# Embedding pairs in quads: both halves of a product on the same partitions, and GpSimd adding half of them

**Trace summary.** The page is one execution under the profiler, slowest core; times in us unless marked ns, Lnnn a source line. Parts: engine busy times, 40 slices in busy tenths (PEclk is TensorE's granted clock), DMA queues, the critical chain, the costliest instruction groups (busy, mean ns, idle before and its releaser), DMA issues.

```text
span 359.4 us, 4510 instructions
## 1 busy us (share of the span) xinstructions
PE 343.5 (96%) x1824; PEld 117.6 (33%) x1824; DVE 249.4 (69%) x243; ACT 22.1 (6%) x35; POOL 139.4 (39%) x154
## 2 busy tenths in 40 slices
PE   0799998999999999999999999999999999999997
PEld 0233332333332333333333333333333332333342
DVE  2384977687879787878888788787878979870000
ACT  1011000000000000000000000000000000000032
POOL 6777777777777777772343500000000000000000
DMA  6972222222233239322131220212000000000000
GB/s 167 256 215 63 83 57 58 83 60 84 55 86 63 80 96 308 88 55 75 40 78 45 71 60 29 60 30 60 29 0 2 0 2 0 0 3 0 0 2 0
DMA packets 14399, 22.87 MB, mean 64 GB/s; under 512 B 3750, under 2 KB 3878, under 8 KB 14379
## 3 DMA queue, kind: packets, MB, share of 16 engines
q1 hardware_dynamic: 9770, 17.86, 16.5%
q0 software_dynamic: 4608, 4.73, 6.2%
HBM read 22.57 MB, written 0.00 MB: 63 GB/s over the span
## 4 chain that ended last, share of the span: by engine, by line
PE 80%; POOL 13%; issue 4%; DMA 1%; DVE 1%; ACT 0%; DVEq 0%
PE ps_t L408 45%; PE ps_z L420 24%; POOL rows L273 13%; PE ps_t L446 5%; PE ps_e L388 2%; PE ps_t L464 2%; PE ps_e L446 2%; DVE prod L355 1%; DMA rows<-in_tbl,ids_sb 1%; DMA ids_sb<-in_ids_t 1%; PE ps_t L470 1%; ACT y_sb L316 0%; DVEq L350 0%
## 5 line engine op out<-in xcount | busy, mean ns | idle before, releaser
L355 DVE TENSOR_TENSOR prod<-ps_t,E 128x1024 f32<-128x1024 f32 x200 | 231.7, 1216 | 60.1 <-PE ps_t L408 58.9
L408 PE MATMUL ps_t<-E,w_sb 64*128 64x512 f32 x800 | 189.2, 606 | 0.2
L273 POOL DMA_INDIRECT rows<-in_tbl,ids_sb x144 | 138.4, 961 | 63.9 <-issue 43.0
L408 PEld LDWEIGHTS ps_t<-E,w_sb 64*128 64x128 f32 x800 | 69.5, 186 | 109.7 <-issue 80.0
L420 PE MATMUL ps_z<-prod,halves 128*32 128x512 f32 x800 | 96.4, 598 | 0.0
L420 PEld LDWEIGHTS ps_z<-prod,halves 128*32 128x32 f32 x800 | 20.8, 109 | 68.0 <-DVE prod L355 34.9
L288 ACT ACTIVATE E<-ps_e 128x512 f32<-128x512 f32 x18 | 10.8, 598 | 231.7 <-PE ps_e L388 209.7
L338 DVE TENSOR_SCALAR prod<-prod,first_row_f 125x512 f32<-125x512 int32 x38 | 16.5, 495 | 11.8 <-PE ps_e L379 5.8
L379 PE MATMUL ps_e<-prod 125*64 125x512 f32 x40 | 12.8, 728 | 11.2 <-DMA prod<-in_tbl 11.2
L446 PE MATMUL ps_t<-z,w_sb 128*128 128x512 f32 (+1 forms) x42 | 18.7, 597 | 0.0
L388 PE MATMUL ps_e<-ident,rows 128*128 128x128 f32 x68 | 11.1, 286 | 2.3 <-DMA rows<-in_tbl,ids_sb 2.3
(11 more groups left out here) (22 smaller groups left out, 12.6 us busy)
## 6 DMA issues: line engine op xcount, KB each, us to landing
w_sb<-in_w_units SPq DMA_DIRECT2D x50, 256.0 KB, 2.6
rows<-in_tbl,ids_sb POOLq DMA_INDIRECT x144, 2.5
w_sb<-in_w SPq DMA_DIRECT2D x7, 256.0 KB
prod<-in_ids_by_field SPq DMA_DIRECT2D x2, 512.0 KB, 9.0
prod<-in_tbl SPq DMA_DIRECT2D x3, 312.5 KB
w_sb<-in_w SPq DMA_DIRECT2D x1, 512.0 KB
prod<-in_tbl SPq DMA_DIRECT2D x1, 250.0 KB
ids_sb<-in_ids_t SPq DMA_DIRECT2D x1, 80.0 KB, 1.8
```

The source lines that it names most:

```text
L273: pool.indirect_dma_start(rows[:, g % G_RING, b, f * DIM:(f + 1) * DIM], None, tables[2 * k + f], bass.IndirectOffsetOnAxis(ap=ids_sb[:, c ...
L355: dve.tensor_tensor(prod[:, slot, 2 * s:2 * s + 2, :], ps_t[:, (2 * n + s) % STEPS, :, :], multiplier, ALU.mult).then_inc(product_ready, 1)
L408: last = pe.matmul(ps_t[:, step % STEPS, j, :], w_sb[at:at + DIM, m % W_RING, col:col + P], E[at:at + DIM, i // 2, :], start=True, stop=True)
```

**Timings so far.**

| what | before |
|---|---|
| median time | 361.19 us |
| profiled execution, its time / its span | 361.39 / 359.4 us |
| TensorE busy, granted clock | 343.5 us (96%), 1.0 |
| VectorE busy (of it 200 multiplies) | 249.4 us (231.7 us) |
| GpSimd busy (of it 144 gathers) | 139.4 us (138.4 us) |
| product matmuls, 800 records | 189.2 us |
| reduction matmuls, 800 records | 96.4 us |
| chain that ended last | PE 80%, POOL 13%, issue 4% |

**Computes.**

```python
e = jnp.stack([tbl_0[ids[:, 0]], tbl_1[ids[:, 1]], ..., tbl_39[ids[:, 39]]], axis=1)  # 512 x 40 x 64
vi, vj = e[:, i_idx, :], e[:, j_idx, :]              # all pairs i < j
viW = jnp.einsum('bpd,pde->bpe', vi, W)              # W: 780 x 64 x 64
z = jnp.einsum('bpe,bpe->bp', viW, vj)
h = jnp.concatenate([z, dense_ctx], axis=1)          # 512 x 796
h = jnp.maximum(h @ W_top1 + b_top1, 0.0)            # 512
h = jnp.maximum(h @ W_top2 + b_top2, 0.0)            # 256
y = h @ W_top3
```

**Modification.** A group of partners is now a quad: four partner fields, 32 dimensions of each, fill 128 partitions. Step 0 of a group makes dimensions 0 to 31 of four pairs for each of the two fields, step 1 makes dimensions 32 to 63 of the same pairs. For that, ScalarE issues four DMAs per field pair that copy `E` into `E4` (quad, half, samples). The 0/1 matrix (`quads`) now sums 32 partitions, and the two halves add up in `ps_z` by two rounds of matmuls; both groups of a couple are reduced together, in four strips at once. The 10 own-pairs groups (`M` is None) keep the old layout. In every second couple from group 20 on, GpSimd adds half 1 to half 0 in place (128x1024, 37 groups), and the second round is left out for these groups. Reductions come four groups later than before (LAG 7), `prod` has 8 slots instead of 4, `E` is a ring of 6, gathers are issued up to 12 groups ahead of need, and the tail's order is adapted. The order of the groups is new: two own-pairs groups go first.

```diff
+ADDED = [n for n, (_, M) in enumerate(GROUPS) if M is not None and n >= 20 and n // 2 % 2 == 1]
...
-    groups.insert(3, groups.pop(0))
+    first = [(KP - 4, None), (KP - 2, None)]
+    return first + [g for g in groups if g not in first]
...
+            def add_halves(n):
+                pool.wait_ge(product_ready, 2 * n + 2)
+                pool.tensor_tensor(prod[:, n % P_RING, 0, :, :], prod[:, n % P_RING, 0, :, :],
+                                   prod[:, n % P_RING, 1, :, :], ALU.add).then_inc(halves_added, 1)
...
-            for u in range(LOOKED_UP, KP):
-                gather(u)
+            u = LOOKED_UP
+            for n in range(NG):
+                while u < KP and first_group(u) <= n + GATHER_LEAD:
+                    gather(u)
+                    u += 1
+                if n in ADDED:
+                    add_halves(n)
...
-                act.activation(E[:, KP - 1 - u, :], e_bank[u], ACT.Copy).then_inc(e_copied, 1)
+                if u >= E_RING:
+                    act.wait_ge(product_ready, 2 * last_group(u - E_RING) + 2)
+                    act.wait_ge(e4_placed[u - E_RING], 64)
+                act.activation(E[:, slot_of(k), :], e_bank[u], ACT.Copy).then_inc(e_copied, 1)
+                if k < 2:
+                    return
+                act.wait_ge(e_copied, place(u) + 1)
+                for f in range(2):
+                    for h in range(2):
+                        to, of = (2 * (k % 2) + f) * HALF, f * DIM + h * HALF
+                        act.dma_start(E4[to:to + HALF, k // 2, h, :], E[of:of + HALF, slot_of(k), :]).then_inc(
+                            e4_placed[u], 16)
...
                 for s in range(2):
+                    if M is not None:
+                        multiplier = E4[:, M, s, None, :].to_broadcast([P, 2, BATCH])
...
-            def reduce(n):
-                pe.wait_ge(product_ready, 2 * n + 2)
...
-                for b in range(BLOCKS):
-                    last = pe.matmul(ps_z[32 * b:32 * b + 32, :], halves[:, at:at + 32],
-                                     prod[:, n % P_RING, b, :], start=(q == 0),
...
+            def reduce_two(n):
...
+                for g in (n, n + 1):
+                    pe.wait_ge(product_ready, 2 * g + 2)
+                    if g in ADDED:
+                        pe.wait_ge(halves_added, ADDED.index(g) + 1)
+                for s in range(2):
+                    for g in (n, n + 1):
+                        if s == 1 and g in ADDED:
+                            continue
...
+                        for j in range(2):
+                            to = 32 * (2 * (g % 2) + j)
+                            last = pe.matmul(ps_z[to:to + 32, :], ones, prod[:, g % P_RING, s, j, :],
...
-                    if at > 1 and at % 2 == 1:
-                        reduce(at - 3)
-                        reduce(at - 2)
+                    if at >= LAG and at % 2 == 1:
+                        reduce_two(at - LAG)
...
-            sum_h1(0, 0, CHUNKS - 1)
-            reduce(NG - 2)
-            for m in range(1, 3):
-                sum_h1(m, 0, CHUNKS - 1)
-            reduce(NG - 1)
+            reduce_two(NG - 6)
...
+            sum_h1(0, 0, CHUNKS - 2)
+            reduce_two(NG - 4)
+            sum_h1(0, CHUNKS - 2, CHUNKS - 1)
+            pe.wait_ge(product_ready, 2 * NG - 2)
+            sum_h1(1, 0, CHUNKS - 1)
+            reduce_two(NG - 2)
```

More of the change, by code:

```diff
@@ L34 @@
 DIM = 64
+HALF = DIM // 2
 DENSE = 16
@@ L37 @@
 KP = FIELDS // 2
-SP_ = KP // 2
+QUADS = FIELDS // 4
 H1, H2 = 512, 256
@@ L46 @@
 G_RING = 4
+E_RING = 6
 W_RING = 12
-P_RING = 4
+P_RING = 8
 STEPS = 3
+LAG = 7
+AHEAD = 1
+GATHER_LEAD = 12
+PARAMS_AT = 12
 def pair(i, j):
@@ L61, in plan_groups @@
     for k in reversed(range(KP)):
-        for M in range(k // 2 + 1, SP_):
-            groups.append((k, [(i, (pair(i, 2 * m), pair(i, 2 * m + 1)), m)
-                               for m in (2 * M, 2 * M + 1) for i in (2 * k, 2 * k + 1)]))
+        groups += [(k, M) for M in range(k // 2 + 1, QUADS)]
         if k % 2 == 0:
[L67 to L70, removed]
-    groups.insert(3, groups.pop(0))
-    return groups
+            groups.append((k, None))
+    first = [(KP - 4, None), (KP - 2, None)]
+    return first + [g for g in groups if g not in first]
 GROUPS = plan_groups()
@@ L81, with pairs_of, last_group @@
 DENSE_AT = 32 * (BLOCKS - 1) + LAST_ROWS
-AHEAD = 1
-PARAMS_AT = 12
+ADDED = [n for n, (_, M) in enumerate(GROUPS) if M is not None and n >= 20 and n // 2 % 2 == 1]
 def arrival(k):
     return KP - 1 - k
+def pairs_of(n):
+    k, M = GROUPS[n]
+    return [[k, k], [k, k]] if M is not None else [[k + 1, k], [k, k]]
 def first_group(u):
     return next((n for n, (k, _) in enumerate(GROUPS) if arrival(k) >= u), NG)
+def last_group(u):
+    return max(n for n in range(NG) for ks in pairs_of(n) for k in ks if arrival(k) == u)
 SPLIT_FIRST = (0, 2, 3, 1)
@@ L104, in place, with slot_of @@
     return SPLIT_FIRST.index(u) if u < FIRST else u
+def slot_of(k):
+    return arrival(k) % E_RING
 def order():
@@ L139, in tower_kernel @@
         first_row_f = sb("first_row_f", [P, len(looked_up)])
-        halves = sb("halves", [P, 2 * (2 * PER_CHUNK - 1)])
+        halves = sb("halves", [P, 62])
+        quads = sb("quads", [P, 60])
         rows = sb("rows", [P, G_RING, BT, 2 * DIM])
-        E = sb("E", [P, KP, BATCH])
+        E = sb("E", [P, E_RING, BATCH])
+        E4 = sb("E4", [P, QUADS, 2, BATCH])
         w_sb = sb("w_sb", [P, W_RING, BLOCKS * P])
-        prod = sb("prod", [P, P_RING, BLOCKS, BATCH])
-        scratch = prod[:].rearrange("p a b n -> p (a b n)")
+        prod = sb("prod", [P, P_RING, 2, 2, BATCH])
+        scratch = prod[:].rearrange("p a s b n -> p (a s b n)")
         small, at = {}, 0
@@ L187, in tower_kernel @@
         ident_ready = sem("ident_ready")
-        halves_zeroed = sem("halves_zeroed")
-        halves_ready = sem("halves_ready")
+        sums_zeroed = sem("sums_zeroed")
+        sums_ready = sem("sums_ready")
         rows_loaded = [sem(f"rows_loaded{i}") for i in range(G_RING)]
@@ L192, in tower_kernel @@
         e_copied = sem("e_copied")
+        e4_placed = [sem(f"e4_placed{u}") for u in range(KP)]
         w_loaded = [sem(f"w_loaded{i}") for i in range(W_RING)]
@@ L195, in tower_kernel @@
         product_ready = sem("product_ready")
-        group_reduced = sem("group_reduced")
+        halves_added = sem("halves_added")
+        two_reduced = sem("two_reduced")
         z_copied = sem("z_copied")
@@ L283, in copy_fields @@
             def copy_fields(u):
+                k = KP - 1 - u
                 if u < LOOKED_UP:
@@ L287, in copy_fields @@
                     act.wait_ge(transposed, u - LOOKED_UP + 1)
-                act.activation(E[:, KP - 1 - u, :], e_bank[u], ACT.Copy).then_inc(e_copied, 1)
-            def copy_z(c):
[L291 to L297, removed]
+                if u >= E_RING:
[10 more added lines that the diff above has]
+                            e4_placed[u], 16)
+            def copy_z(c):
+                act.wait_ge(two_reduced, PER_CHUNK // 2 * (c + 1))
+                act.activation(z[:, c, :], ps_z[:], ACT.Copy).then_inc(z_copied, 1)
             for u in SPLIT_FIRST:
@@ L304, in _ @@
                         copy_fields(at)
-                elif at % 2 == 1 and (at - 1) % PER_CHUNK == 0 and at > 1:
-                    copy_z(at // PER_CHUNK - 1)
-            copy_z(CHUNKS - 1)
+                elif at % 2 == 1 and at > LAG and (at - LAG + 2) % PER_CHUNK == 0:
+                    copy_z((at - LAG) // PER_CHUNK)
+            copy_z(CHUNKS - 2)
+            act.wait_ge(two_reduced, NU)
+            top = 32 * (BLOCKS - 1)
+            act.activation(z[0:top, CHUNKS - 1, :], ps_z[0:top, :], ACT.Copy).then_inc(z_copied, 1)
             act.wait_ge(params_loaded, 16 * (CHUNKS + 5))
@@ L319, in _ @@
         def _(dve):
[L320 to L324, removed]
+            dve.memset(halves[:], 0.0).then_inc(sums_zeroed, 1)
+            dve.memset(quads[:], 0.0).then_inc(sums_zeroed, 1)
+            dve.wait_ge(sums_zeroed, 2)
+            for h in range(2):
+                dve.memset(halves[h * DIM:(h + 1) * DIM, 30 + h:31 + h], 1.0).then_inc(sums_ready, 1)
+            for t in range(4):
+                dve.memset(quads[t * HALF:(t + 1) * HALF, 28 + t:29 + t], 1.0).then_inc(sums_ready, 1)
             dve.wait_ge(first_row_ready, len(looked_up))
@@ L342, in multiply @@
             def multiply(n):
-                slot = n % P_RING
+                k, M = GROUPS[n]
                 if n >= P_RING:
-                    dve.wait_ge(group_reduced, n - P_RING + 1)
-                blocks = GROUPS[n][1]
-                for s in range(2):
-                    m0, m1 = blocks[2 * s][2], blocks[2 * s + 1][2]
-                    dve.wait_ge(e_copied, max(place(arrival(m)) for m in (m0, m1)) + 1)
-                    dve.wait_ge(step_done, 2 * n + s + 1)
```

(114 more changed lines are left out.)

**After the run.** The kernel now needs 3.3% less time.

The changed kernel takes 349.35 us (median of 4 runs, 349.04 to 349.95), the kernel before on the same chip 361.36 us: a ratio of 0.9671 (95% interval 0.965 to 0.9691), 12.0 us less. The profiled execution has a span of 346.9 us, 12.5 us less than before.

The account below looks back on a forecast made before the run. The prediction took TensorE to bound the kernel, busy 49.94 of 50 us. From 361.2 us it took 14.6 us of left-out rounds and added 3.7 us for late reductions: 350.3, say 350.5 us, range 347 to 355.

Parts of the forecast that it names:

- 17 x 0.86 = 14.6: TensorE from group 22 on: 20 couples with added halves, less three holding an own-pairs group, save 14.6 us.
- What a round is worth: TensorE's reduction of a couple: sixteen records took 1.92 us, eight 1.06 us, so one round of matmuls is 0.86 us.
- two matmuls side by side take as long as four: TensorE's reduction in couples with an own-pairs group: the second round stays, so three of 20 couples save nothing.
- That TensorE keeps the pace: Loop after the change: two couples need about 10.1 us of TensorE against 9.3 us of VectorE.
- What is given back: Reductions starting four groups later leave two couples undone while TensorE waits for gathers: 2 x 1.85 = 3.7 us paid later.
- the wait ahead of group 8: TensorE at the start: it already waited 1.13 us at 57.50 for gathered rows; the deferred reductions become idle time there.
- The sum: Whole kernel: 361.2 - 14.6 + 3.7 = 350.3, say 350.5 us.
- The copies into the quad layout: DMA copies of E into E4, behind other work: should cost under 1 us.
- That the adds are hidden: GpSimd's 37 adds, 2 to 3 us each expected, with six groups of slack before a sum is read.
- The 3.6 us of the prediction: GpSimd from group 22 to the end: 215 us, gathers take 80, so 37 adds stay hidden up to about 3.6 us each.
- The strongest way to slower: GpSimd's adds hold up VectorE's multiplies on SBUF, 37 x 2.3 = 85 us more, ending near 385 us; slower overall 0.09.
- the 45 us free: VectorE's spare time, some 45 us, against the 85 us that held-up multiplies would add.

**Why the prediction was right.**

Main cause: TensorE set the pace from about 70 us to the end, and the change takes a round of reduction matmuls off it in 17 couples of groups, 0.86 us each. The same kernel with GpSimd's adds taken out and both rounds put back in every couple took 364.24 us instead of 349.35 us: 14.9 us, where 17 x 0.86 = 14.6.

**What a round is worth.** The prediction took 0.86 us from the difference between a reduction of sixteen records and one of eight. The trace after shows 1.86 us from a reduction to the next products with two rounds and 1.00 us with one. It also held that two matmuls side by side take as long as four, so that a couple with an own-pairs group gains nothing: that couple took 1.86 us with 12 records, as one with 16 does.

**That TensorE keeps the pace.** Predicted were 10.1 us for two couples against 9.3 us of VectorE. Measured were 10.12 us, with VectorE multiplying for 9.22 us of them. VectorE's margin has shrunk to under a microsecond in two couples.

**What is given back.** The prediction said that reductions that start four groups later leave two couples of them undone when TensorE waits for gathered rows, and that 2 x 1.85 = 3.7 us are paid later. With no adds at all, moving the reductions back to their early place took the kernel from 364.24 to 360.47 us, 3.8 us. The place was partly misjudged: it named the wait ahead of group 8, and the profiled execution of the changed kernel had no wait there. It waited earlier (2.15 us at 46.64) and later (1.43 us at 65.76). The sum doesn't depend on the place, since the gathers pace TensorE until 66 us in either case. The copies into the quad layout, which the prediction put at under 1 us, did not show as a cost: with early reductions and no adds, all that is left of the change came out 1.0 us below the kernel before.

**That the adds are hidden.** With the 37 adds left out and the second round still skipped the kernel took 350.26 us, no faster than with them, and in the profiled executions both take 281.1 us from the last wait for rows to the end. An add took 2.37 us, within the 2 to 3 us that were expected. That there is a limit, and not far off, was shown too: with each add done twice (4.7 us for a group) the kernel took 396.35 us, and TensorE waited 33.6 us for sums and had a mean granted clock of 0.957. The 3.6 us of the prediction lie between the two lengths and were not themselves tested.

**The strongest way to slower** was that the adds hold up VectorE's multiplies. They did not: a multiply took 1217 ns with 37 adds beside the multiplies, 1216 ns before. These multiplies read one input from PSUM and one from SBUF. By the Trainium skill, page "SBUF — State Buffer", section "Who interferes with whom", a VectorE instruction with at most one SBUF input, outside its two-port modes, doesn't contend with GpSimd. The trace agrees. The price that the prediction gave this rival, 385 us, does not follow from its own terms: 85 us less the 45 us free are 40 us, and on its 350.3 us that makes 390 us.

The Trainium skill, page "GPSIMD Engine Reference", section "Performance versus the Vector engine", has an add of 2048 float32 per partition at 4497 ns. Half of that, as an estimate for 1024, is 2.25 us, and the measured 2.37 us is near it.

**The remaining microsecond.** The sum gave 350.3 us, the kernel took 349.35 us. In the profiled executions the terms that the sum lacked are 0.65 us from rows that arrived earlier, two pauses of TensorE of 0.34 us that are gone, and some 0.3 us in the tail. The first differs by more from trace to trace (the same transposes started between 65.76 and 67.47 us in the five traces of kernels with the new layout), so that the sum came this close is partly luck. The pauses are not explained.

**What to carry to other kernels.**

Price work by the engine that sets the pace: here 0.86 us of the full engine were bought with 4.7 us of one that stood idle, and that pays until the helper falls behind. From there the full engine waits for it (33.6 us with every add done twice) and loses some of its clock with the waits. Count matmuls that run side by side as rounds, since half a round costs a whole one. And when work is deferred to give a helper time, look at what the main engine does in the meantime: if it is waiting for input at the start anyway, deferred work is idle time there and a bill at the end. Here the reductions had no need to be late until the first couple with adds, which comes after that start. Starting early and falling behind only from there might save up to the 3.8 us; that is an estimate from the two kernels without adds, and no run tested it.

**What the runs showed of the hardware that was not expected.**

After TensorE had stood for 2.15 us (to 46.64), its granted clock was 0.50, the lower of the two levels of 1.2 and 2.4 GHz, for the next 3.4 us and then 0.99. Busy time by stretch of the changed kernel:

```profile
46.60:50.00 3.40, 3.36 (x10) 1.90 (x12) 0.29 (x2) 0.60 (x1) 2.48 (x4) 0.50 0.17 39
50.00:54.00 4.00, 4.00 (x20) 1.40 (x16) 4.00 (x4) 0.00 (x0) 3.08 (x4) 0.99 0.53 147
```

Four transposes took 1.11 us there and 0.66 us at 56.27. It cost nothing in the end, as TensorE waited for rows again at 65.76. The kernel with early reductions and no adds, which has no such wait, kept 1.00 throughout that stretch.

ScalarE is held by the DMAs that it issues. Its timeline in the changed kernel, with the matmuls whose result it copies at 35.24:

```profile
31.40 1.93 PE L395 MATMUL ps_t<-prod 125*64 125x512 f32 x4
32.13 3.07 ACTq L301 DMA_DIRECT2D E<-E  x4
35.24 0.60 ACT L294 ACTIVATE E<-ps_t 128x512 f32<-128x512 f32 x1 [3.14 <-issue]
35.87 2.44 ACTq L301 DMA_DIRECT2D E<-E  x4
```

Four issues took 2.4 to 3.1 us. The matmuls ended at 33.33 and the copy started at 35.24, when the issues were done, so it came 1.9 us late; TensorE waited 0.74 us for it. Here the gathers were the limit at that time, so it does not show in the result.
